# Centred layer norms with late scaling, a shorter quantisation and reordered last cross-attention steps in a perceiver block

**Profiler page.** One profiled execution on the slowest core, in us unless ns is written; L12 is line 12 of the kernel. 1 busy time (PEld: TensorE's weight loads), 2 busy tenths in 40 slices (PEclk: granted clock), 3 DMA queues, 4 the chain that ended last, 5 costly groups with the idle time before them and its releaser, 6 DMA issues.

```text
span 348.3 us, 5207 instructions
## 1 busy us (share of the span) xinstructions
PE 327.4 (94%) x2002; PEld 275.3 (79%) x2002; DVE 262.7 (75%) x407; ACT 201.7 (58%) x288; POOL 15.6 (4%) x43
## 2 busy tenths in 40 slices
PE   5999999999999898989999798989799999999995
PEld 5878778777777676668876597779699999999993
DVE  2699844653444547876689989768999999999984
ACT  4636634143444526641277689455688787978861
POOL 1200000000010000002000200020000000000000
PEclk9899999999999999999999999999999999999999
DMA  6997301300012200231785479564389999999100
GB/s 200 416 375 260 119 3 30 121 2 1 2 46 76 90 2 0 93 120 40 291 306 195 134 270 381 214 243 179 140 348 360 363 333 387 338 376 379 49 2 30
DMA packets 17544, 63.71 MB, mean 183 GB/s; under 512 B 2128, under 2 KB 2256, under 8 KB 15600
## 3 DMA queue, kind: packets, MB, share of 16 engines
q1 hardware_dynamic: 16832, 61.02, 47.5%
q0 software_dynamic: 688, 2.36, 2.2%
HBM read 63.11 MB, written 0.26 MB: 182 GB/s over the span
## 4 chain that ended last, share of the span: by engine, by line
PE 72%; DVE 19%; issue 3%; ACT 3%; DMA 2%; POOL 0%; SPq 0%; DVEq 0%; ACTq 0%; POOLq 0%
PE proj L1172 11%; PE proj L1174 11%; PE proj L1173 11%; PE pvp L1605 6%; DVE hl L722 5%; PE sps L1172 4%; PE sps L1174 4%; PE sps L1173 4%; PE sps L1294 3%; PE pvp L1316 3%; PE tps L1304 3%; PE pvp L1609 3%; DMA raw<-in_ctx 2%; PE tps L1596 1%; DVE hl L1061 1%
## 5 line engine op out<-in xcount | busy, mean ns | idle before, releaser
L424 ACT ACTIVATE hl<-raw 128x2048 fp32r<-128x2048 f32 (+3 forms) x39 | 55.9, 1432 | 20.6 <-PE proj L1174 10.4
L424 ACT ACTIVATE hl<-area 128x1408 fp32r<-128x1408 f32 (+2 forms) x39 | 52.4, 1372 | 4.7 <-PE tps L1174 4.7
L1172 PE MATMUL proj<-hl 128*128 128x512 f32 x128 | 52.8, 412 | 2.3 <-DVE hl L791 2.3
L1174 PE MATMUL proj<-hl 128*128 128x512 f32 x128 | 50.7, 396 | 0.0
L1173 PE MATMUL proj<-hl 128*128 128x512 f32 x128 | 50.5, 394 | 0.0
L1061 DVE TENSOR_TENSOR hl<-area,hl 128x1408 fp32r<-128x1408 f32 x26 | 42.1, 1618 | 1.2 <-ACT hl L424 1.1
L722 DVE TENSOR_TENSOR hl<-raw,hl 128x2048 fp32r<-128x2048 f32 (+1 forms) x19 | 40.2, 2117 | 3.3 <-ACT hl L424 3.3
L1172 PEld LDWEIGHTS proj<-hl 128*128 128x128 f32 x128 | 24.4, 191 | 8.9 <-DVE hl L791 2.5
L1174 PEld LDWEIGHTS proj<-hl 128*128 128x128 f32 x128 | 24.3, 190 | 5.4
L1173 PEld LDWEIGHTS proj<-hl 128*128 128x128 f32 x128 | 24.5, 192 | 4.5
L1172 PE MATMUL sps<-hl,yTh 128*128 128x352 f32 (+1 forms) x76 | 26.6, 350 | 0.8 <-DVE hl L1061 0.8
(11 more groups left out here) (259 smaller groups left out, 683.8 us busy)
## 6 DMA issues: line engine op xcount, KB each, us to landing
area<-in_w1r SPq DMA_DIRECT2D x12, 704.0 KB, 6.6
area<-in_w3r SPq DMA_DIRECT2D x12, 704.0 KB, 8.0
area<-in_w2r SPq DMA_DIRECT2D x7, 768.0 KB, 5.9
raw<-in_wom SPq DMA_DIRECT2D x4, 1024.0 KB, 4.8
raw<-in_ctx SPq DMA_DIRECT2D x3, 1024.0 KB, 12.2
raw<-in_wqu SPq DMA_DIRECT2D x4, 768.0 KB, 4.3
raw<-in_w2r SPq DMA_DIRECT2D x4, 768.0 KB, 6.0
raw<-in_w1r SPq DMA_DIRECT2D x4, 704.0 KB, 6.7
```

The lines of the kernel that those rows point to most:

```text
L424: return nc.scalar.activation(o, i, ACT.Copy)
L1172: nc.tensor.matmul(o, w[0], m[0], start=start, stop=False)
L1174: return nc.tensor.matmul(o, w[0], m[1], start=False, stop=stop)
```

**Starting point.**

| what | value |
|---|---|
| median of 3 runs | 350.17 us (349.9 to 350.23) |
| profiled execution, its own time | 350.17 us |
| its span | 348.3 us |
| TensorE matmuls, busy | 327.4 us, 94% of the span |
| VectorE, busy | 262.7 us, 75% |
| ScalarE, busy | 201.7 us, 58% |
| GpSimd, busy | 15.6 us, 4% |
| first real matmul starts | 7.93 us |
| granted TensorE clock, 8 to 10 us and 10 to 12 us | 0.63 and 0.52 |
| the same, 12 to 14 us and later | 1.00 |
| exponentials of the last pair of heads start | 149.26 and 150.41 us |
| second layer norm: statistics start, transposes start | 163.85 and 166.37 us |
| third layer norm: statistics start, transposes start | 232.71 and 235.29 us |
| from 238 us to the end: TensorE, VectorE busy | 103.9 and 100.7 of 111 us |

**Task.**

```python
def _layernorm(x, eps=1e-05):
    return (x - mean(x)) / sqrt(var(x) + eps)
def _dyn_quant(x):
    s = max(max(abs(x), axis=-1) / 127.0, 1e-8)
    return clip(round(x / s), -127, 127), s
# x: (2, 64, 512), ctx: (2, 1024, 512)
def cross_attention(x, ctx, mask):     # 16 heads of 32
    q = w8a8_linear(x, wq, bq)         # quantised rows times quantised weights
    k, v = ctx @ wk.T + bk, ctx @ wv.T + bv
    o = softmax(q @ k.T / sqrt(32) + mask) @ v
    return w8a8_linear(o, wo, bo)
def latent_attention(x):               # 16 heads, causal, rope
    kv_c, q_c = x @ Wkd.T + bkd, x @ Wqd.T + bqd
    k_r = rope(x @ Wkr.T + bkr)
    ...
def experts(x):                        # shared expert and the best 4 of 16
    scores = sigmoid(x @ gate_w.T) + gate_b
    shared = silu(x @ w1_shared) * (x @ w3_shared) @ w2_shared
    routed_e = silu((x @ w1_e) * (x @ w3_e)) @ w2_e
    ...
x = x + cross_attention(_layernorm(x), ctx, mask)
x = x + latent_attention(_layernorm(x))
x = x + experts(_layernorm(x))
```

**Patch.**

- `layer_norm` is replaced by `centre` for the second and third norm: the addition of the residual also gives the row sum, y is the centred row without the factor 1/deviation, and the statistics and the inverse deviation follow it. The factor is applied to the results of the products instead (down projection, rotary keys, the two expert products, the gate).
- The second quantisation clips after the transposes, in the copy out of PSUM; the maximum and the scale are one step.
- The low halves of matrices 7 and 8 of the stream are taken by GpSimd instead of VectorE.
- The row minimum of the second half of the keys starts from that of the first, so the joining step goes. The last four score buffers and the transposes of some late heads have places of their own; the second row of scales goes to another PSUM bank; the order of steps of the last pairs of heads changes.
- The first quantised row is copied by VectorE instead of ScalarE.
- The numbers of `keep_warm` matmuls change: 22 for 10 at the start, 9 for 18, 3 for 4, 6 for 14, and 3 for 4.

```diff
@@ -51,7 +51,9 @@
...
         vbuf = [area[:, 5120 + 4096 * b:5120 + 4096 * (b + 1)].rearrange("p (t n) -> p t n", t=8) for b in range(B)]
-        sbuf = area[:, 13312:16384].rearrange("p (r k) -> p r k", r=3)
+        slot_at = [13312 + KEYS * (w % 3) for w in range(12)] + [0, KEYS, 13312 + KEYS, 13312 + 2 * KEYS]
+        pbuf = [area[:, c:c + KEYS] for c in slot_at]
+        last_user = [None] * 3 + list(range(9)) + [None, None, 10, 11]
         wq_raw = area[:, 13312:15360].rearrange("p (t n) -> p t n", t=4)
@@ -160,6 +162,9 @@
...
+        def tbank(w):
+            return proj if w >= 11 and w % 2 else tps
+
         up_ps = [misc[:, :], pvp[:, :]]
@@ -168,8 +173,8 @@
         raw_in = [sem(f"raw_in{i}") for i in range(RAW)]
-        hi_done, lo_done = sem("hi_done"), sem("lo_done")
-        x_second, x_bias, bk_in, qrn_r, ropeq_step, f_lo13h = sem("x_second"), sem("x_bias"), sem("bk_in"), sem("qrn_ready"), sem("rope_q_step"), sem("f_lo13_half")
+        hi_done, lo_done, lo_pool = sem("hi_done"), sem("lo_done"), sem("lo_by_pool")
+        x_bias, bk_in, qrn_r, ropeq_step, f_lo13h = sem("x_bias"), sem("bk_in"), sem("qrn_ready"), sem("rope_q_step"), sem("f_lo13_half")
         x_in, wq_in, wo_in, small_in, mask_in = sem("x_in"), sem("wq_in"), sem("wo_in"), sem("small_in"), sem("mask_in")
@@ -180,6 +185,7 @@
...
         stats, vareps, rstd = sem("ln_stats"), sem("ln_var_eps"), sem("ln_rstd")
+        neg_rstd, row_sum, row_mean = sem("ln_neg_rstd"), sem("ln_row_sum"), sem("ln_neg_mean")
         wq_q, wo_q = sem("wq_quantised"), sem("wo_quantised")
@@ -232,8 +238,12 @@
+        LO_POOL = (7, 8)
+
         def split_at(q):
-            return lo_done, q + 1
+            if q in LO_POOL:
+                return lo_pool, LO_POOL.index(q) + 1
+            return lo_done, q + 1 - sum(p < q for p in LO_POOL)
@@ -260,7 +270,7 @@
...
                 if q >= RAW:
-                    sp.wait_ge(lo_done, q - RAW + 1)
+                    sp.wait_ge(*split_at(q - RAW))
                 sp.dma_start(raw[:, q % RAW, 0:stream[q][1]], stream[q][0]).then_inc(raw_in[q % RAW], 16)
@@ -385,6 +395,12 @@
...
+            for q in LO_POOL:
+                gp.wait_ge(hi_done, q + 1)
+                if q > LO_POOL[0]:
+                    gp.wait_ge(lo_pool, q - LO_POOL[0])
+                nc.gpsimd.tensor_tensor(where[q][1][:, :], raw[:, q % RAW, :], where[q][0][:, :], ALU.subtract).then_inc(lo_pool, 1)
+            gp.wait_ge(lo_pool, 2)
             gp.wait_ge(pv_mm, NPAIR)
@@ -414,6 +430,8 @@
...
             inverse_deviation(2)
+            gp.wait_ge(rstd, 3)
+            nc.gpsimd.tensor_scalar(small[:, 62:63], small[:, 61:62], -1.0, None, ALU.mult).then_inc(neg_rstd, 1)
             gp.wait_ge(f_lo2, NE - ERAW + 1)
@@ -465,8 +483,6 @@
...
-            act.wait_ge(xqT_mm, 1)
-            copy(xqT[:, :], misc[:, 0:256].bitcast(BF16)).then_inc(xqT_ready, 1)
             act.wait_ge(consts, 6)
@@ -490,15 +506,15 @@
             def exp_pair(w):
-                act.wait_ge(nm_ready, w // 2 + 1)
-                s = sbuf[:, w % 3, :]
+                act.wait_ge(s_red, 4 * (w // 2) + 3 + w % 2)
+                s = pbuf[w]
                 nc.scalar.activation(s, s, ACT.Exp, bias=nmax[:, w:w + 1], scale=-1.0, accum_out=rsum[:, w:w + 1]).then_inc(e_done, 1)
...
                     act.wait_ge(pv_mm, w // 2)
-                copy(ptbuf[w % 2][:, 0:512], tps[0][:, :]).then_inc(pt_a, 1)
+                copy(ptbuf[w % 2][:, 0:512], tbank(w)[0][:, :]).then_inc(pt_a, 1)
@@ -548,13 +564,12 @@
...
+            hi(7)
             pt_evac(10)
-            hi(7)
             pt_evac(11)
...
             ot_evac(5)
-
             pt_evac(12)
@@ -675,11 +690,11 @@
...
-            def h1_copy(n, func=ACT.Copy):
+            def h1_copy(n, func=ACT.Identity):
                 act.wait_ge(f_h1, n + 1)
...
                     act.wait_ge(f_h3, n - 1)
-                nc.scalar.activation(h1c[n % 2], proj[n % 2][:, 0:FH], func).then_inc(f_h1c, 1)
+                nc.scalar.activation(h1c[n % 2], proj[n % 2][:, 0:FH], func, scale=small[:, 61:62]).then_inc(f_h1c, 1)
@@ -689,7 +704,8 @@
...
             act.wait_ge(gate_mm, 1)
-            nc.scalar.activation(lg[:, 0, :], misc[:, 0:NE], ACT.Exp, scale=-1.0).then_inc(gate_e, 1)
+            act.wait_ge(neg_rstd, 1)
+            nc.scalar.activation(lg[:, 0, :], misc[:, 0:NE], ACT.Exp, scale=small[:, 62:63]).then_inc(gate_e, 1)
             h1_copy(0, ACT.Silu)
@@ -727,10 +743,16 @@
...
-            def layer_norm(n):
+            def centre(n, addend):
+
+                nc.vector.tensor_tensor_reduce(x[:, :], x[:, :], addend, 1.0, 0.0, ALU.add, ALU.add,
+                                               accum_out=small[:, 56:57]).then_inc(row_sum, 1)
+                v.wait_ge(row_sum, n)
+                nc.vector.tensor_scalar(small[:, 57:58], small[:, 56:57], -1.0 / D, None, ALU.mult).then_inc(row_mean, 1)
+                v.wait_ge(row_mean, n)
+                nc.vector.tensor_scalar(y[:, :], x[:, :], small[:, 57:58], None, ALU.add).then_inc(y_ready, 1)
                 link(nc.vector.bn_stats(st[:, 0:6], x[:, :]))
                 nc.vector.bn_aggr(mv[:, :], st[:, 0:6]).then_inc(stats, 1)
-                normalise(n)
@@ -750,9 +772,9 @@
...
-                scales(src if n == 0 else None, small[:, 32:33], small[:, 33 + n:34 + n], small[:, 35:36])
-                link(nc.vector.tensor_scalar(tmp[:, :], src, small[:, 35:36], QMAX, ALU.mult, ALU.min))
-                link(nc.vector.tensor_scalar(tmp[:, :], tmp[:, :], -QMAX, ROUND, ALU.max, ALU.add))
+                if n == 0:
+                    scales(src, small[:, 32:33], small[:, 33:34], small[:, 35:36])
+                link(nc.vector.tensor_scalar(tmp[:, :], src, small[:, 35:36], ROUND, ALU.mult, ALU.add))
                 nc.vector.tensor_scalar(xq[:, :], tmp[:, :], ROUND, None, ALU.subtract).then_inc(xq_ready, 1)
@@ -773,11 +795,11 @@
...
                 v.wait_ge(xqT_mm, n + 1)
-                nc.vector.tensor_copy(xqT[:, :], misc[:, 0:256].bitcast(BF16)).then_inc(xqT_ready, 1)
+                nc.vector.tensor_scalar(xqT[:, :], misc[:, 0:256].bitcast(BF16), QMAX, -QMAX, ALU.min, ALU.max).then_inc(xqT_ready, 1)
...
                 v.wait_ge(sw_mm, n + 1)
-                nc.vector.tensor_copy(swrow[:, :], proj[0][:, :]).then_inc(sw_row, 1)
+                nc.vector.tensor_copy(swrow[:, :], sps[:, 0:512]).then_inc(sw_row, 1)
@@ -816,6 +838,7 @@
...
             v_evac(7)
+            xqT_copy(0)
             weight_scales(wo_raw, 1, wo_in)
@@ -844,26 +867,22 @@
...
                 v.wait_ge((mask_in, mask1_in)[i // 4], 32)
+                if c:
+                    v.wait_ge(s_red, 4 * i + 2)
                 for h2 in range(2):
                     w = 2 * i + h2
-                    if w >= 3 and c == 0:
-                        v.wait_ge(t_mm, 2 * (w - 2))
-                    m = 16 + 4 * (i % 4) + 2 * c + h2
-                    nc.vector.tensor_tensor_reduce(sbuf[:, w % 3, CH * c:CH * (c + 1)], sps[:, CH * h2:CH * (h2 + 1)],
-                                                   mask[:, CH * c:CH * (c + 1)], -1.0, 3e38, ALU.add, ALU.min,
-                                                   accum_out=nmax[:, m:m + 1]).then_inc(s_red, 1)
-
-            def joint_max(i):
-
-                v.wait_ge(s_red, 4 * (i + 1))
-                m = 16 + 4 * (i % 4)
-                nc.vector.tensor_tensor(nmax[:, 2 * i:2 * i + 2], nmax[:, m:m + 2], nmax[:, m + 2:m + 4], ALU.min).then_inc(nm_ready, 1)
+                    if c == 0 and last_user[w] is not None:
+                        v.wait_ge(t_mm, 2 * (last_user[w] + 1))
+                    first, both = nmax[:, 16 + w:17 + w], nmax[:, w:w + 1]
+                    nc.vector.tensor_tensor_reduce(pbuf[w][:, CH * c:CH * (c + 1)], sps[:, CH * h2:CH * (h2 + 1)],
+                                                   mask[:, CH * c:CH * (c + 1)], -1.0, first if c else 3e38, ALU.add, ALU.min,
+                                                   accum_out=both if c else first).then_inc(s_red, 1)
...
                     v.wait_ge(pv_mm, w // 2)
-                nc.vector.tensor_copy(ptbuf[w % 2][:, 512:1024], tps[1][:, :]).then_inc(pt_d, 1)
+                nc.vector.tensor_copy(ptbuf[w % 2][:, 512:1024], tbank(w)[1][:, :]).then_inc(pt_d, 1)
@@ -883,14 +902,12 @@
...
             reduce_half(0, 1)
-            joint_max(0)
             v_evac(19)
...
             reduce_half(1, 1)
-            joint_max(1)
             pt_evac(1)
@@ -898,7 +915,6 @@
...
             reduce_half(2, 1)
-            joint_max(2)
             pt_evac(3)
@@ -906,7 +922,6 @@
...
             reduce_half(3, 1)
-            joint_max(3)
             pt_evac(5)
@@ -918,7 +933,6 @@
...
             reduce_half(4, 1)
-            joint_max(4)
             pt_evac(7)
@@ -927,7 +941,6 @@
...
             reduce_half(5, 1)
-            joint_max(5)
             pt_evac(9)
@@ -937,15 +950,11 @@
...
             reduce_half(6, 1)
```

(55 more changed lines are left out.)

**Predicted.** TensorE was taken as the limit over most of the span, waiting in places for serial VectorE, ScalarE and GpSimd steps. Gains 1.3 + 1.9 + 0.6 + 3.4 + 0.3 - 1.0 = 6.5 us gave 343.7 us, range 341.5 to 347.0.

**Effect.** Change in run time: -1.4%.

The changed kernel takes 345.37 us (median of 4 runs, 345.19 to 345.5) against 350.2 us on the same chip: ratio 0.9856, 95% interval 0.9838 to 0.9874. That is 4.8 us less; 343.7 us was predicted, in a range of 341.5 to 347.0.

What follows compares the result with a forecast made beforehand.

Steps and rivals of the forecast that it cites:

- the two norms: Second and third layer norm, statistics to transposes: of 2.52 us some 0.85 remain, so 1.7 us gained each, 3.4 for both.
- The start: First matmuls: 22 fillers last until about 8.4 us, the first twelve real matmuls should find the full clock; net about 1.3 us.
- The last pairs of heads: End of cross-attention: two subtractions go to GpSimd, last probabilities get own buffers; exponentials about 2.4 us earlier, net 1.9 us.
- Quantisation: The quantisation loses one 0.44 us pass and one small step: 0.6 us gained.
- Fillers behind the norms: One filler fewer behind each of the two layer norms gives 0.3 us.
- What was set against it: Losses of 1.0 us: statistics delay the third norm's first product about 0.5, fused scalings of the expert products cost 0.5.
- The way to the other side: GpSimd's two-input subtractions at 18 us each end near 175, key projection waits eight microseconds: 351 us; chance of slower 0.04.

**Why the prediction was right, and where its terms missed.**

The kernel went from 350.2 to 345.37 us (ratio 0.9856, interval 0.9838 to 0.9874); 343.7 us with a range of 341.5 to 347.0 was forecast. The direction and the largest term were right; the forecast gain of 6.5 us was 1.7 us too large, mostly at the start. One term, the last pairs of heads, came out near its size for another reason than the one given.

**Main cause: the two norms.** Before, the statistics, GpSimd's inverse deviation (two steps, 0.23 and 0.58 us) and the normalising pass stood between the addition and the transposes of each norm; afterwards only a step of 0.16 us and one pass of 0.50 us do. The norms gave 1.78 and 1.85 us in the traces, where 1.7 each was forecast. With the two norms alone put back as before, and the fillers around them, the kernel took 348.77 us: 3.4 of the 4.8 us are theirs, net of what the late scaling costs. Up to 0.35 of that may be a load in latent attention that took longer in that execution, so at least 3.0 us are the norms'.

**The start: forecast 1.3 us, measured 0.2. This is the step that failed.** The prediction took 22 instead of 10 fillers (matmuls with no use of their own) to spare TensorE its slow first matmuls, and counted the time as gained for good. The clock did what was forecast: the granted clock was 0.57 from 8 to 12 us before and 1.00 after. In the changed kernel's trace the fillers took 7.83 us and ended at 9.2, not 8.4, and the first product was done 0.60 us earlier. But the late end is not what cost the gain. The fillers of five kernels with the same start took 6.54 to 8.13 us; where they took 6.54 and ended at 7.9 us, the first product was done 1.46 us earlier than before (11.18 against 12.64), as much as was forecast, and the first scores still started only 0.28 us earlier (63.36 against 63.64). What the sum left out is the path beside TensorE: the load of the values' weights, ScalarE's rounding of them at 13.92 us, the copy of the second key tile behind it, and VectorE's steps behind that. In all eight traces, those of the kernel before, of the changed one and of six variants of it, the first scores start 49.5 us after that rounding (49.49 to 49.57), whether the first product was done at 11.2 or at 12.7 us; of the measured 0.22 us, 0.15 is the earlier start of that rounding (13.92 against 14.07). No run moved that load alone, so that it sets the scores is read from this constant interval.

TensorE meets this path last at 39.9 us, where it waits for VectorE and ScalarE, which quantise the output weights (chain of the changed kernel, part):

```profile
33.31 2.20 DVE small L766
...
35.95 2.57 ACT area L465 x4
38.52 0.58 ACT keys_a L458
39.10 0.03 issue
39.13 0.76 DVE keys_b L820
39.89 0.04 issue
39.93 0.50 PE proj L1179
```

Fewer fillers would not have saved the forecast: with 10 the first product was done at 12.68 us, with 16 at 11.56, and the first scores started at 63.76 us with both.

**The last pairs of heads: forecast 1.9 us, measured 1.7** (1.89 less the 0.22 of the start). The forecast rested on two 2.29 us subtractions that leave VectorE for GpSimd, and on buffers of their own for the last probabilities. The last exponentials start 3.55 us earlier, more than the 2.4 forecast, and less of it is kept: TensorE's own order takes over. With the row of scales (two matmuls that spread the scales of the output weights over the partitions) moved from between the last two sets of transposes into the wait behind them the kernel took 344.56 us, so the row, 0.86 us, stands on the chain. The move of two subtractions to GpSimd matters little: on VectorE again they cost 0.4 us (345.74 us), since the second finds VectorE idle. New order and buffers account for the rest, some 1.3 us, by subtraction; they were not run apart. That the sum of this term came close is in part luck.

**Quantisation: forecast 0.6 us, measured 0.5** (2.37 - 1.89). One pass and one small step less: the quantised rows are ready at 157.71 instead of 160.19 us, 0.59 us more than the 1.89 that came in. Of this 0.11 us goes again: twelve fillers hold TensorE until 158.05, and from the rows to the copy of their transposes it takes 0.60 us instead of 0.49. This is read from the traces; no run had fewer fillers there.

**Fillers behind the norms: forecast 0.3 us for both, measured none.** At the second norm, from the transposes to the first product with the low half lie 3.38 us before (166.37 to 169.75) and 3.39 after (162.22 to 165.61): the filler less does not bring it forward. The third norm is in the next term.

**What was set against it: forecast 1.0 us, measured about 0.9, made up otherwise.** That the sum comes close is luck. The statistics now stand ahead of the low half of y; at the third norm this and one filler less leave 0.11 us of loss, not 0.5. The expert stage loses 0.42 us: 0.34 of it where it starts (measured against the kernel with the norms put back), since gate exponential, silu and first product with their scalings stand one behind the other (0.28, 0.56 and 0.58 us against 0.18, 0.47 and 0.52). The fifteen fused products after that cost less than 0.1 us together, where 0.5 us had been set for the fused scalings. And latent attention loses 0.40 us, which the forecast did not have: ScalarE waits 1.83 us for the first matrix of the query up projection instead of 1.43.

```profile
180.21 1.50 ACT L424 ACTIVATE hl<-raw 128x1536 fp32r<-128x1536 f32 x1 [1.43 <-DMA raw<-in_wqu]
```

```profile
176.46 1.49 ACT L442 ACTIVATE hl<-raw 128x1536 fp32r<-128x1536 f32 x1 [1.83 <-DMA raw<-in_wqu]
```

The first line is of the kernel before, the second of the changed one: VectorE frees the buffer 4.15 us earlier, the rounding follows 3.75 earlier. With the norms put back that wait was 2.19 us. Why the load takes longer was not tried.

**The way to the other side did not come.** It was that GpSimd's subtractions hold up the key projection, for 351 us. GpSimd's subtraction of 2,048 columns had been scaled from a select of another kind, and the 18 us for two inputs from no row; it took 4.5 to 4.6 us, and the second was done by 149.9 us.

**What to carry to other kernels.**

Take out of a serial chain what only scales the result: with the norm's factor applied to the products, the statistics and the power left the path and gave 1.8 us at each norm. A faster TensorE at the start is worth only what the loads and the other engines let through: 1.5 us at the first product became 0.3 at the first scores. Look for the interval that stays the same in all traces (here 49.5 us behind one rounding) and at what starts it. When a reordering makes inputs ready earlier, look at what the in-order engine has ahead of their use: 0.86 us lay in one matmul pair that belonged in a wait. And look where work moved to an idle engine lands: GpSimd's subtraction, started 8.3 us later, fell on VectorE's quantisation and cost 1.3 us.

**What the runs showed of the hardware.**

VectorE and GpSimd hold each other up, in both directions. In a kernel in which ScalarE rounded matrix 8 later, so that GpSimd's subtraction of it ran from 153.64 to 158.18, VectorE's one-input fp32 pass within SBUF took 1.74 us instead of 0.48 and ended at 158.46. In the changed kernel GpSimd's step on one column, 0.22 us before, took 1.63 and ended at 164.71, just behind VectorE's subtraction of two SBUF operands (162.90 to 164.63); at the third norm it took 1.43 us and ended at 232.05, behind a subtraction that ended at 231.96. No step of the chain that ended last waited for either. (The Trainium skill, SBUF — State Buffer, section SBUF: two separate sides, tells of a port pair that whichever of the two starts first holds for its whole instruction, in the case of VectorE one in a 2-port mode or with two SBUF inputs; the cases here agree in that the one that started second ended within 0.3 us of the end of the first.) VectorE's reductions and copies out of PSUM beside GpSimd's subtractions, from 137.4 to 149.9, kept their 0.68 to 0.75 us.

In the first microseconds the granted clock of the profile and the length of the matmuls do not agree. The filler matmuls of the kernel before took 0.21 us a pass from 1.36 on (4.26 us for 20 passes), those ahead of the second norm's transposes 0.116 (4.18 us for 36), and the granted clock reads 1.00 for both. With 22 fillers, in the changed kernel, the passes of a 2 us stretch go from 11 to 15 at 6 us, as the windows show (start:end, length, TensorE busy and passes, then weight loads, VectorE, ScalarE, GpSimd, clock, DMA share, GB/s):

```profile
4.00:6.00 2.00, 2.00 (x11) 2.00 (x10) 0.24 (x1) 0.63 (x1) 0.00 (x0) 1.00 0.64 172
6.00:8.00 2.00, 2.00 (x15) 2.00 (x15) 1.19 (x3) 1.29 (x3) 0.00 (x0) 1.00 1.05 405
```

The moment at which they become faster differs from one execution to the next, with the same start of the kernel: in two of five traces a stretch had 19 passes from 4 us on, in the other three 11 there and 14 to 20 from 6 us on. So the same 44 passes took from 6.54 us, as in this line of the kernel with the later rounding of matrix 8, to 8.13 us.

```profile
1.37 6.54 PE L1237 MATMUL pvp<-ones 128*128 128x128 f32 x44 [1.37 <-POOL ones L367]
```
